# A token-routed expert stage: TensorE's program written out for 64 blocks, and the expert's number read at another place

## The chip, the cores and the metric

The kernel runs on one core of a Trainium2 chip. The core has five engines, each with its own program and its own sequencer: TensorE (matmuls, PE in the profile; its weight loads are PEld), VectorE (DVE), ScalarE (ACT), GpSimd (POOL) and SyncE (SP, which issues transfers). Engines wait for each other by semaphores. The metric is device time in microseconds (us) of one execution. Before the change the median of three runs was 1094.83 us (1093.09 to 1096.40).

## The reference, cut to what matters

The whole model embeds 32 images (36 patches and a class row each) and 32 texts (77 tokens through four gated convolution and state-space layers) into 32 x 114 rows of 256 numbers, adds a causal attention and then a mixture of experts. The change lies in the mixture of experts alone:

```
logits = jnp.einsum('bsd,ed->bse', x, w_router)          # 8 experts
top_vals, top_idx = jax.lax.top_k(logits, 2)
rw = jax.nn.softmax(top_vals, axis=-1)
gate = jnp.einsum('bsd,efd->ebsf', x, w_gate)            # 256 -> 512, per expert
up = jnp.einsum('bsd,efd->ebsf', x, w_up)
h = jax.nn.silu(gate) * up
y = jnp.einsum('ebsf,edf->bsed', h, w_down)              # 512 -> 256
sel = jnp.take_along_axis(y, top_idx[..., None], axis=2)
out = jnp.sum(rw[..., None] * sel, axis=2)               # then a layer norm
```

The reference computes all experts for all rows. The kernel computes only the two chosen ones: 3648 rows x 2 choices are sorted by expert into 64 blocks of 128 rows, each block of one expert.

## The kernel before, in words

Every engine's program was written by hand; no planner sets an order. In order of time there are the embedding, four text layers, the attention with the router (whose indirect transfers sort the rows by expert into `xrows`), then the experts' stage from about 698 us to 1044 us of the span, and a tail in which the sums are read back from `yrows`, normalized and stored.

In the experts' stage a block j goes through these steps. SyncE loads its 128 rows from `xrows` into one of two buffers `x_g[k]`, two blocks ahead. TensorE turns them (`turn_block`, two transposes at L1621). ScalarE makes the upper half `x_hi` (L1026) and a plain copy (L1028), VectorE the lower half `x_lo` (L2157): products are split into upper and lower halves for precision. TensorE then runs `gate_up`: it reads the number `e` of the block's expert from the table `expert_i` into a register (`value_load`, L1625; in the trace a TENSOR_LOAD with register operations and a check behind it), takes the columns of the gate's and up's weights that belong to `e`, and does ten matmuls at L1631 to L1640 (the last runs in two passes). ScalarE applies silu to the gate (L1033), VectorE multiplies by the up product (`hidden`, L2129, which raises the semaphore `f_hh`). TensorE turns the result (`turn_hidden`, four transposes at L1646, after waiting for `f_hh`), ScalarE makes its upper half (L1044), VectorE its lower half (`lower_hidden`, L2151, which raises `ht_lower`). TensorE multiplies by the down weights (`down`, twelve matmuls at L1657 to L1659, after `ht_lower` and after the halves of the down weights, which VectorE (L2135) and GpSimd (L1269) make for each block). ScalarE weights the rows (L1052) and GpSimd adds them to `yrows` by an indirect transfer (L1262).

TensorE's order interleaves neighbouring blocks. Its step j is: gate and up of j, transposes of the rows of j + 1, down of j - 1, transposes of the hidden rows of j. The expert's number is read at the head of gate and up, thus behind the hidden transposes of the preceding block. Blocks 0, 1, 2 and 63 are written out; blocks 3 to 62 run in a loop of 30 turns over two blocks, an odd one and an even one (L1674). Inside the loop the semaphores' thresholds depend on the loop's counter and are computed in registers. VectorE, ScalarE and GpSimd loop over four blocks, SyncE over two; on VectorE every odd block has one operation more (L2162). Below, "odd half" is the stretch of a pair that begins with the row transposes behind gate and up of an odd block.

Of the kernel before, what the change touches and what calls it, by code (L numbers as in the profile page):

```python
# [41 lines left out]
EXPERTS, FFN = 8, 512  # L42
# [3 lines left out]
BLOCKS = FULL_BLOCKS + EXPERTS - 1  # L46
# [41 lines left out]
class Chain:  # L88
# [11 lines left out]
    def wait(self, n):  # L100
        self.eng.wait_ge(self.sem, self.base + n)
# [82 lines left out]
def build(nc, patches, patches_tail, tokens, tok_w, tok_b, cls, pos_enc, tok_emb, pos_emb, w_in, w_b, w_c, w_out,  # L184
          small, ln_gb, wqk, wv, bv, rel_bias, w_gate, w_up, w_down, ffn_gb, consts, out):
    ctx = ExitStack()
    with ctx:
        def sb(name, shape, dt=F32):
            return ctx.enter_context(nc.sbuf_tensor(name, shape, dt))
# [37 lines left out]
        expert_i = sb("expert_i", [P, BLOCKS], I32)  # L227
# [527 lines left out]
        def _(act):  # L755
# [101 lines left out]
            def upper_weights(k):  # L857
                act.wait_ge(ld_ffn, 32 * (k // 2 + 1))
                hi, _, raw = FFN_HALVES[k]
                act.activation(hi, raw, ACT.Copy).then_inc(w_upper, 1)  # L860
# [441 lines left out]
        def _(pe):  # L1302
# [313 lines left out]
            def turn_block(j, k, turn_):  # L1616
                pe.wait_ge(x_in[k], turn_ * 16 + 16)
                wait(pe, f_raw, j)
                wait(pe, f_low, j)
                for d in range(DC):  # L1620
                    mm = pe.transpose(bank[2][:, d * P:(d + 1) * P], x_g[k][:, d * P:(d + 1) * P], ident)  # L1621
                mm.then_inc(f_tr, 1)

            def gate_up(j, k):
                e = pe.value_load(expert_i[0:1, bass.ds(j, 1)], min_val=0, max_val=EXPERTS - 1)  # L1625
                cols = bass.ds(e * FFN, FFN)
                pe.wait_ge(f_trc, j + 1)
                wait(pe, f_silu, j)
                for d in range(DC):
                    for w in (wg_hi, wg_lo):  # L1630
                        pe.matmul(bank[0][:, :], x_hi[:, k, d, :], w[:, d, cols], start=(d == 0 and w is wg_hi), stop=False)  # L1631
                pe.wait_ge(f_low, j + 1)
                for d in range(DC):
                    mm = pe.matmul(bank[0][:, :], x_lo[:, k, d, :], wg_hi[:, d, cols], start=False, stop=(d == DC - 1))  # L1634
                mm.then_inc(f_gm, 1)
                wait(pe, f_hh, j)
                pe.wait_ge(f_raw, j + 1)
                for x, w in ((x_lo, wu_hi), (x_hi, wu_hi), (x_hi, wu_lo)):
                    pe.matmul(bank[1][:, :], x[:, k, 0, :], w[:, cols], start=(x is x_lo), stop=False)  # L1639
                pe.matmul(bank[1][:, :], x_raw[k], wu_s[:, cols], start=False, stop=True).then_inc(f_um, 1)  # L1640

            def turn_hidden(j, k):
                pe.wait_ge(f_hh, j + 1)
                wait(pe, ht_lower, j)
                for c in range(FC):
                    mm = pe.transpose(bank[3][:, c * P:(c + 1) * P], f_h[:, c * P:(c + 1) * P], ident)  # L1646
                mm.then_inc(f_hm, 1)

            def down(j, k):
                pe.wait_ge(ht_lower, j + 1)  # L1650
                wait(pe, f_yc, j - 1)
                for c in range(FC):
                    if c < DOWN_CUT:
                        pe.wait_ge(wd_lower, j * DOWN_CUT + c + 1)
                    else:
                        pe.wait_ge(wd_lower_pool, j * (FC - DOWN_CUT) + c - DOWN_CUT + 1)
                    pe.matmul(bank[4 + k][:, 0:D], ht_hi[:, c, :], wd_half[c][:, 0, :], start=(c == 0), stop=False)  # L1657
                    pe.matmul(bank[4 + k][:, 0:D], ht_hi[:, c, :], wd_half[c][:, 1, :], start=False, stop=False)  # L1658
                    pe.matmul(bank[4 + k][:, 0:D], ht_lo[:, c, :], wd_half[c][:, 0, :], start=False, stop=(c == FC - 1))\  # L1659
                        .then_inc(f_dm, 1)  # L1660

            def expert_step(j, k, turn_):
                gate_up(j, k)
                turn_block(j + 1, 1 - k, turn_)
                down(j - 1, 1 - k)
                turn_hidden(j, k)

            turn_block(0, 0, 0)
            gate_up(0, 0)
            turn_block(1, 1, 0)  # L1670
            turn_hidden(0, 0)
            expert_step(1, 1, 1)
            expert_step(2, 0, 1)
            with pe.Fori(1, BLOCKS // 2 - 1) as pair:  # L1674
                expert_step(pair * 2 + 1, 1, pair + 1)
                expert_step(pair * 2 + 2, 0, pair + 1)
            gate_up(BLOCKS - 1, 1)
            down(BLOCKS - 2, 0)
            turn_hidden(BLOCKS - 1, 1)
            down(BLOCKS - 1, 1)  # L1680

# [606 lines left out]
```

## Time and profile before

| what | value |
|---|---|
| median of three runs | 1094.83 us |
| profiled execution | 1095.01 us |
| its span, first to last instruction | 1093.2 us |
| TensorE's mean granted clock | 0.938 of full speed |
| busy: PE, DVE, ACT, POOL | 86%, 78%, 65%, 64% |
| chain that ended last, by engine | PE 68%, DVE 11%, POOL 6%, DMA 5%, issue 4% |
| transfers of instructions | queue 8: 35 packets, 0.57 MB; queue 14: 40 packets, 0.33 MB |

Busy time counts an engine's own operations. What a sequencer does by itself (register operations, branches, waits) isn't counted as busy; it can be asked for by line, and then stands under PEldq for TensorE. Ends of matmuls are modelled, so the distance from one start to the next is the safer reading. "Idle before" names the operation whose semaphore is taken to have ended a wait; "issue" is a wait for nothing that the profile shows.

### The profile page before, as it was taken

How to read it: one execution, taken by the hardware profiler on the slowest of the kernel's cores; microseconds unless marked ns; L12 is line 12 of the kernel's file. 1: busy time of each engine (PE TensorE's matmuls, PEld its weight loads, DVE VectorE, ACT ScalarE, POOL GpSimd, SP SyncE). 2: the span in 40 equal slices, each digit the busy share in tenths (PEclk: the TensorE clock that was granted, in tenths of full speed). 3: DMA queues.
4: the chain of work that ended last, by engine and by line, in shares of the span. 5: the costliest groups of instructions: out<-in, count | busy, mean ns of one | idle time of the engine just before them, and what ended most of it. 6: DMA issues, size and time to landing. Idle time of an engine off the chain costs nothing.

```text
span 1093.2 us, 22635 instructions
## 1 busy us (share of the span) xinstructions
PE 942.5 (86%) x5934; PEld 822.3 (75%) x5935; DVE 856.3 (78%) x2084; ACT 711.0 (65%) x1661; POOL 698.1 (64%) x761
## 2 busy tenths in 40 slices
PE   4877999999999999998888972499999999999910
PEld 3777988999999999998666752277777777777710
DVE  1566999999999999998778767277777777777738
ACT  0466866878788878666698853166666666666633
POOL 4534867688767876898617767355666655566646
PEclk8998999999999999999999975599999999999955
DMA  9551001000100010022168226223233333323264
GB/s 271 149 149 64 2 1 69 1 1 1 68 1 2 1 25 1 11 59 58 38 206 274 68 70 228 67 45 53 48 48 53 48 48 51 51 48 53 39 151 138
DMA packets 54753, 75.50 MB, mean 69 GB/s; under 512 B 9366, under 2 KB 46996, under 8 KB 52630
## 3 DMA queue, kind: packets, MB, share of 16 engines
q1 hardware_dynamic: 32926, 49.47, 15.0%
q0 software_dynamic: 16640, 18.53, 10.2%
q10 hardware_dynamic: 5112, 6.59, 2.2%
q8 instruction: 35, 0.57, 0.2%
q14 instruction: 40, 0.33, 0.1%
HBM read 45.38 MB, written 29.14 MB: 68 GB/s over the span
## 4 chain that ended last, share of the span: by engine, by line
PE 68%; DVE 11%; POOL 6%; DMA 5%; issue 4%; ACT 3%; SPq 2%; POOLq 0%; DVEq 0%; ACTq 0%
PE bank L1339 16%; PE bank L1403 8%; PE bank L1631 7%; PE bank L1640 5%; PE bank L1639 4%; PE bank L1657 3%; PE bank L1634 3%; PE bank L1659 3%; PE bank L1658 3%; PE bank L1646 3%; DMA xtok<-in_tok_emb,tokens_s 2%; POOL xrows L1232 2%; PE bank L1387 2%; DVE arena_b L1811 1%; SPq L567 1%
## 5 line engine op out<-in xcount | busy, mean ns | idle before, releaser
L1811 DVE SCALAR_TENSOR_TENSOR arena_b<-bank,sml,arena_b 128x304 f32<-128x304 f32 (+2 forms) x384 | 194.2, 522 | 13.9 <-ACT arena_b L809 10.9
L1339 PE MATMUL bank<-xt_hi,w_hi 128*128 128x308 f32 x512 | 163.3, 319 | 4.4 <-DVE arena_b L1811 2.9
L1339 PE MATMUL bank<-x_low,w_hi 128*128 128x308 f32 x512 | 157.1, 307 | 0.0
L1339 PE MATMUL bank<-xt_hi,w_lo 128*128 128x308 f32 x512 | 157.0, 307 | 0.0
L2135 DVE TENSOR_TENSOR wd_half_a<-arena_b,wd_half_a 128x256 fp32r<-128x256 f32 x128 | 111.9, 912 | 43.7 <-ACT wd_half_c L1039 41.0
L1269 POOL TENSOR_TENSOR wd_half_b<-arena_b,wd_half_b 128x256 fp32r<-128x256 f32 x64 | 47.0, 734 | 139.3 <-ACT wd_half_b L1039 139.3
L1140 POOL TENSOR_TENSOR u_halves<-arena_b,u_halves 128x308 fp32r<-128x308 f32 x128 | 107.2, 853 | 35.7 <-ACT arena_b L821 35.5
L1134 POOL TENSOR_TENSOR y_lo<-arena_b,y_hi 128x308 fp32r<-128x308 f32 x128 | 108.0, 855 | 32.6 <-ACT y_hi L833 32.3
L1262 POOL DMA_INDIRECT yrows<-arena_a,dest_i x64 | 99.9, 1561 | 13.3 <-issue 10.1
L1339 PEld LDWEIGHTS bank<-xt_hi,w_hi 128*128 128x128 f32 x512 | 97.9, 191 | 8.3 <-DVE arena_b L1811 6.2
L1232 POOL DMA_INDIRECT xrows<-arena_b,slot_i x64 | 77.8, 1215 | 32.8 <-issue 22.6
L1339 PEld LDWEIGHTS bank<-xt_hi,w_lo 128*128 128x128 f32 x512 | 98.2, 192 | 0.0
L1339 PEld LDWEIGHTS bank<-x_low,w_hi 128*128 128x128 f32 x512 | 97.7, 191 | 0.0
L1026 ACT ACTIVATE x_hi<-bank 128x256 fp32r<-128x256 f32 x64 | 24.7, 386 | 96.9 <-PE bank L1621 96.9
L809 ACT ACTIVATE arena_b<-bank,sml 128x308 f32<-128x308 f32 x128 | 76.9, 601 | 9.2 <-PE bank L1339 4.4
L1403 PE MATMUL bank<-w_hi,y_hi 128*128 128x256 f32 (+1 forms) x320 | 82.1, 283 | 0.0
L1403 PE MATMUL bank<-w_lo,y_hi 128*128 128x256 f32 (+1 forms) x320 | 81.7, 282 | 0.0
L1819 DVE SCALAR_TENSOR_TENSOR bank<-arena_b,sml,bank 128x308 f32<-128x308 f32 x128 | 68.2, 534 | 13.6 <-PE bank L1388 12.9
L827 ACT ACTIVATE arena_b<-bank 128x308 f32<-128x308 f32 x128 | 53.8, 421 | 29.5 <-PE bank L1339 29.1
L833 ACT ACTIVATE y_hi<-arena_b 128x308 fp32r<-128x308 f32 x128 | 58.6, 459 | 21.4 <-DVE arena_b L1827 18.2
L2129 DVE TENSOR_TENSOR arena_b<-bank,arena_b 128x512 f32<-128x512 f32 x64 | 44.3, 692 | 34.8 <-PE bank L1640 31.8
L1640 PE MATMUL bank<-wu_s,arena_a 128*128 x128 | 66.2, 598 | 0.0
(232 smaller groups left out, 2982.8 us busy)
## 6 DMA issues: line engine op xcount, KB each, us to landing
arena_b<-xrows SPq DMA_DIRECT2D x64, 129.5 KB, 2.0
wg_raw<-in_w_gate SPq DMA_DIRECT2D x4, 1024.0 KB, 7.5
yrows<-arena_b SPq DMA_DIRECT2D x1, 3648.0 KB, 18.7
h_all<-seq SPq DMA_DIRECT2D x8, 448.0 KB
w_raw<-in_w_in SPq DMA_DIRECT2D x3, 1024.0 KB, 5.1
arena_b<-in_w_down SPq DMA_DIRECT2D x3, 1024.0 KB, 8.7
wu_raw<-in_w_up SPq DMA_DIRECT2D x2, 1024.0 KB, 7.2
wu_s<-in_w_up SPq DMA_DIRECT2D x2, 1024.0 KB, 7.7
```

Of the source, the lines that this page charges most:

```text
L809: act.activation(u[s % 2][:, c, :], x_bank(c)[:, 0:GT], ACT.Identity, bias=SML(W_CB + s // GROUPS * FC + c), scale=conv_w(s // GROUPS, c, ...
L1134: pool.tensor_tensor(y_half(y_lo, s, c), y_full[:, c, :], y_half(y_hi, s, c).bitcast(F32), ALU.subtract)\
L1140: pool.tensor_tensor(u_halves[s % 2][:, 1, c, :], u[s % 2][:, c, :], u_halves[s % 2][:, 0, c, :].bitcast(F32), ALU.subtract).then_inc(pool ...
L1232: pool.indirect_dma_start(xrows, bass.IndirectOffsetOnAxis(ap=to, axis=0), a_x[g % ROW_SETS][:, b, :], None).then_inc(x_sent[g % ROW_SETS] ...
L1262: pool.indirect_dma_start(yrows, bass.IndirectOffsetOnAxis(ap=dest_i[:, m:m + 1], axis=0), f_y[m % 2], None, compute_op=ALU.add).then_inc( ...
L1339: mm = pe.matmul(out_, in_half(w, layer, d, slice(c * P, (c + 1) * P)), x[:, d, :], start=(k == 0), stop=(k == len(pairs) - 1))
L1403: return pe.matmul(out_tile(j), y[:, c, PAIR_AT[j]:PAIR_AT[j] + PAIR_ROWS[j]], out_half(w, s // GROUPS, c), start=False, stop=stop, skip_g ...
L1631: pe.matmul(bank[0][:, :], x_hi[:, k, d, :], w[:, d, cols], start=(d == 0 and w is wg_hi), stop=False)
L1640: pe.matmul(bank[1][:, :], x_raw[k], wu_s[:, cols], start=False, stop=True).then_inc(f_um, 1)
L1811: dve.scalar_tensor_tensor(acc[:, :, back_:TXT], x[:, :, 0:TXT - back_], conv_w(s // GROUPS, c, tap), acc[:, :, back_:TXT], ALU.mult, ALU. ...
L1819: dve.scalar_tensor_tensor(y1, u[s % 2][:, c, :], SML(W_D + s // GROUPS * FC + c), y1, ALU.mult, ALU.add)\
L2135: dve.tensor_tensor(wd_half[c][:, 1, :], wd_s[c][:, bass.ds(e * D, D)], wd_half[c][:, 0, :].bitcast(F32), ALU.subtract).then_inc(wd_lower, 1)
```

## The change

TensorE's loop and its written-out head and tail are replaced by one Python loop over all 64 blocks, which writes every block out in the program. The expert's number becomes a value that is read by a function of its own, with a constant address, and passed to `gate_up`. It is read ahead of the hidden transposes of the preceding block rather than behind them. The sequence of TensorE's matmuls and transposes, their operands and what their semaphores wait for stay as they were; the thresholds are constants now. The programs of the other engines are the same.

```diff
-            def gate_up(j, k):
-                e = pe.value_load(expert_i[0:1, bass.ds(j, 1)], min_val=0, max_val=EXPERTS - 1)
+            def expert_of(j):
+                return pe.value_load(expert_i[0:1, j:j + 1], min_val=0, max_val=EXPERTS - 1)
+
+            def gate_up(j, k, e):
                 cols = bass.ds(e * FFN, FFN)
                 pe.wait_ge(f_trc, j + 1)
                 wait(pe, f_silu, j)
...
-            def expert_step(j, k, turn_):
-                gate_up(j, k)
-                turn_block(j + 1, 1 - k, turn_)
-                down(j - 1, 1 - k)
-                turn_hidden(j, k)
-
             turn_block(0, 0, 0)
-            gate_up(0, 0)
-            turn_block(1, 1, 0)
-            turn_hidden(0, 0)
-            expert_step(1, 1, 1)
-            expert_step(2, 0, 1)
-            with pe.Fori(1, BLOCKS // 2 - 1) as pair:
-                expert_step(pair * 2 + 1, 1, pair + 1)
-                expert_step(pair * 2 + 2, 0, pair + 1)
-            gate_up(BLOCKS - 1, 1)
-            down(BLOCKS - 2, 0)
+            for j in range(BLOCKS):
+                e = expert_of(j)
+                if j:
+                    turn_hidden(j - 1, (j - 1) % 2)
+                gate_up(j, j % 2, e)
+                if j + 1 < BLOCKS:
+                    turn_block(j + 1, (j + 1) % 2, (j + 1) // 2)
+                if j:
+                    down(j - 1, (j - 1) % 2)
             turn_hidden(BLOCKS - 1, 1)
             down(BLOCKS - 1, 1)
```

## Rows read from the trace of the kernel before

**Rows 1.** Page: busy us of each engine (share of the span), records.

```profile
PE 942.5 (86%) x5934; PEld 822.3 (75%) x5935; DVE 856.3 (78%) x2084; ACT 711.0 (65%) x1661; POOL 698.1 (64%) x761
```

**Rows 2.** Busy time by stretch: PE, PEld, DVE, ACT, POOL, then clock, DMA share, GB/s.

```profile
740.00:1020.00 280.00, 279.05 (x1536) 219.12 (x1535) 214.18 (x450) 176.19 (x476) 167.37 (x159) 1.00 0.31 50
```

**Rows 3.** Timeline of PE, two blocks: start us, duration us, line, operation.

```profile
805.62 0.38 PE L1621 MATMUL bank<-cst,arena_b 128*128 128x128 f32 x2
805.75 0.36 PE L1657 MATMUL bank<-wd_half_a,ht_hi 128*128 128x256 f32 x1
...
807.27 0.60 PE L1646 MATMUL bank<-cst,arena_b 128*128 128x128 f32 x4
807.70 0.49 PE L1631 MATMUL bank<-wg_hi,x_hi 128*128 x1
...
810.74 0.38 PE L1621 MATMUL bank<-cst,arena_b 128*128 128x128 f32 x2
811.02 0.38 PE L1657 MATMUL bank<-wd_half_a,ht_hi 128*128 128x256 f32 x1
...
812.54 0.60 PE L1646 MATMUL bank<-cst,arena_b 128*128 128x128 f32 x4
813.20 0.49 PE L1631 MATMUL bank<-wg_hi,x_hi 128*128 x1
...
816.24 0.38 PE L1621 MATMUL bank<-cst,arena_b 128*128 128x128 f32 x2
```

**Rows 4.** TensorE's sequencer, lines 1625, 1674: ns min/median/max, first and last start.

```profile
L1625 PEldq FUSED_REGOPS  x2: 42/96/151, 806.6 to 807.1; - x2
...
L1674 PEldq ALU_OP  x1: 32/32/32, 811.8 to 811.8; - x1
L1674 PEldq COMPARE_BRANCH  x1: 208/208/208, 811.9 to 811.9; - x1
...
L1625 PEldq TENSOR_LOAD <-expert_i x1: 299/299/299, 812.3 to 812.3; - x1
...
L1674 PEldq COMPARE_BRANCH  x1: 76/76/76, 1034.2 to 1034.2; - x1
...
L1625 PEldq TENSOR_LOAD <-expert_i x1: 301/301/301, 711.1 to 711.1; - x1
```

**Rows 5.** Timeline of DVE over the same two blocks.

```profile
805.89 0.69 DVE L2129 TENSOR_TENSOR arena_b<-bank,arena_b 128x512 f32<-128x512 f32 x1 [0.83 <-PE bank L1640]
...
810.21 0.68 DVE L2151 TENSOR_TENSOR ht_lo<-bank,ht_hi 128x512 fp32r<-128x512 f32 x1
811.01 0.69 DVE L2129 TENSOR_TENSOR arena_b<-bank,arena_b 128x512 f32<-128x512 f32 x1
...
815.02 0.68 DVE L2151 TENSOR_TENSOR ht_lo<-bank,ht_hi 128x512 fp32r<-128x512 f32 x1
```

**Rows 6.** Timeline of PE after blocks 0 and 1, written out before the loop.

```profile
706.21 0.66 PE L1646 MATMUL bank<-cst,arena_b 128*128 128x128 f32 x4 [0.43 <-DVE arena_b L2129]
707.09 0.49 PE L1631 MATMUL bank<-wg_hi,x_hi 128*128 x1 [0.22 <-issue]
...
711.75 0.60 PE L1646 MATMUL bank<-cst,arena_b 128*128 128x128 f32 x4
712.10 0.48 PE L1631 MATMUL bank<-wg_hi,x_hi 128*128 x1
```

**Rows 7.** Timeline of PE: the first and the last start of 27 periods.

```profile
736.36 0.38 PE L1621 MATMUL bank<-cst,arena_b 128*128 128x128 f32 x2
...
1022.53 0.38 PE L1621 MATMUL bank<-cst,arena_b 128*128 128x128 f32 x2
```

**Rows 8.** Page: queue 8; row loads, 740 to 1020; PE's waits, 60 to 690.

```profile
q8 instruction: 35, 0.57, 0.2%
...
arena_b<-xrows SPq DMA_DIRECT2D x52, 129.5 KB, 2.0
...
PE bank L1387 <- issue: 1.6, 4, 0.6
```

## The prediction

> **What bounds the kernel now.** I read the page's totals first [rows 1]: TensorE is busy 86% of the span, more than any other engine. Then busy time by stage [rows 2]: in the stretch that the change touches, the experts, the PE column says 279.05 of 280 us, so nothing seems to be left there. But matmuls are pipelined and their ends are modelled, so a busy PE can hide a wait. I therefore went to the timeline and compared starts with starts. [Rows 3] show one period of two blocks, from one pair of input transposes (L1621) to the next but one, 805.62 to 816.24, or 10.62 us. Between 736.36 and 1022.53 there are 27 such periods [rows 7], 10.60 us each, so the one shown is typical.
>
> Two places differ between the halves. The four transposes of L1646 take the same time in both, yet the next gate matmul (L1631) starts 0.43 us after the first of them in the half that stays inside the loop's body (807.27 to 807.70) and 0.66 us after it where the loop goes back (812.54 to 813.20). In straight code, after block 1, it is 0.35 us (711.75 to 712.10) [rows 6]. So about 0.08 and 0.3 us are lost, and the modelled ends cover both.
>
> The next view says why: the sequencer's own instructions [rows 4]. The multiply on VectorE that makes the hidden rows (L2129) ends at 805.89 + 0.69 = 806.58 and at 811.01 + 0.69 = 811.70 [rows 5]. The first thing that TensorE's sequencer does behind the transposes that wait for this product comes right after: a register operation of L1625 at 806.6, the loop's ALU_OP at 811.8. So the sequencer stands at those transposes until VectorE is done, although the down products before them keep the array busy meanwhile. Only then come the loop's compare-and-branch (208 ns; 76 ns the one time that it isn't taken), the register load of the expert's number (TENSOR_LOAD, 299 ns, at 812.3), its arithmetic and check, and the first gate matmul at 813.20: 1.4 us of sequencer work against 0.44 us of transposes and what was left of the down products.
>
> The other place is VectorE. In the odd half the multiply starts at 805.89, 0.27 after the transposes at 805.62; the last step of VectorE's chain (L2151) ends at 810.21 + 0.68 = 810.89, and the down products that wait for it start at 811.02 [rows 3, 5]. This half is set by VectorE: 5.40 us from 805.62 to 811.02. In the even half L2151 ends at 815.02 + 0.68 = 815.70, well before the transposes at 816.24, and ahead of each odd half's multiply VectorE stands idle, 0.83 us before 805.89, put down to TensorE's L1640.
>
> **The change part by part.** The matmuls, their order and their operands stay the same.
>
> *The loop goes.* Per pair the sequencer loses a compare-and-branch (0.21 us), the ALU_OP before it and the counters' updates behind it: from 811.8 to 812.3, 0.5 us of the 1.4. Thresholds that were computed in registers become constants; that work now lies under matmuls and I cost it at nothing.
>
> *The load moves ahead of the transposes.* It no longer stands behind the wait for L2129. Its cover is the down products. From the load to the first gate matmul the sequencer needs 813.20 - 812.3 = 0.9 us. How early can it start? After block 1 it started at 711.1 [rows 4], 0.65 us before the transposes at 711.75, although it stands behind them in the program; so the sequencer is ahead of the array by several matmuls, and at least by this, when nothing stops it. The same lead, counted from the end of the down products (812.54 in rows 3), puts the load at about 811.9 and the gate's matmul ready at 812.8, ahead of 812.54 + 0.36 = 812.90 when the array can take it. The bounds: with no lead at all the load starts near 812.4, the gate at 813.3, and nothing is won; with the full lead the gap is the 0.35 of straight code. I take 0.36, next to the one row that shows straight code. No other queue is passed and no DMA is issued by the moved step; behind the load on TensorE wait the transposes of L1646, for which ScalarE's upper half waits next, and these have about the same 0.1 us to spare (811.9 and a little over half of the 0.9).
>
> *What is late next.* In the odd half, where the load costs 0.08, the down products of the next block still wait for L2151. Coming 0.08 us earlier to a wait is worth nothing, so those 30 places count zero (2.4 us if VectorE were not there). In the even half VectorE has that 0.83 us to spare, more than the 0.30 that goes. So the new period is 5.40 (VectorE's half) + 1.52 (down products, 811.02 to 812.54) + 0.36 + 3.04 (gate and up, 813.20 to 816.24) = 10.32 us, against 10.60.
>
> *The start.* After block 0 the gate came 0.88 us behind the transposes (706.21 to 707.09), these having waited for VectorE, with 0.22 of it shown as "issue" [rows 6]. With the load ahead of that wait it should be near 0.36: 0.5 us.
>
> *More code.* TensorE's two blocks become 64. All records of PE and PEld are 11,869 [rows 1]; 60 blocks of 29 matmuls and 29 weight loads ran from the loop, 3,480. The rest came with the 35 packets of queue 8 [rows 8], about 240 records a packet, and the same view of 740 to 1020 has no line for that queue, so the loop fetched nothing. 58 blocks more are then 14 packets more. Upper end of what one may cost: a whole load from issue to landing, 2.0 us for a block's rows [rows 8], 28 us in all. Lower end: nothing. From 60 to 690 us TensorE ran straight code with all but a few of those packets, and its waits on "issue" are 1.6 us in total, under 0.1 a packet. I take zero, the nearest row allowing 1 us.
>
> **The sum.** 31 ends of even blocks (2 to 62) x 0.28 = 8.7, and 0.5 at the start: 9.2 us. The profiled execution took 1095.01 us (span 1093.2 and 1.8 around it), so 1085.8. The median shown is 1094.83, 0.2 below it: 1085.6. What comes after TensorE's last product starts earlier by the same 9.2.
>
> **A rule against it.** The row is the one told above: the sequencer's register operations begin at 806.6 and 811.8, right behind the ends at 806.58 and 811.70 [rows 4, 5]. The Trainium skill, *Advanced Engine Details and Errata*, section Sequencer Loop, has it otherwise: an engine's instruction is pushed into that engine's queue and waits there for its semaphores, while the sequencer goes on to read others. By that rule the load would never have stood behind VectorE, and moving it would win nothing.
>
> **The rivals.**
> *No change.* The gap after the transposes isn't the sequencer's: that its instructions follow the ends of L2129 is chance, and the gate waits for something that the change leaves alone. Then the period stays 10.60 and the time 1094.8. The skill's section above would lead there. For it: no view names the releaser of the gate's matmul. Against it: two coincidences within 0.1 us, and the straight code after block 1, which has the same waits without the gap.
> *Twice the gain.* VectorE's chain in the odd half gets shorter once TensorE's timing shifts, and TensorE alone sets the pace: both halves 0.14 + 1.52 + 0.36 + 3.04 = 5.06, the period 10.12, 31 x 0.48 + 0.5 = 15.4 us won, 1079.4. Against it: that chain starts 0.27 us after TensorE's transposes before and after the change, and nothing in it is touched.
> *Slower.* TensorE's sequencer stands at a fetch of code at each of the 14 block boundaries of its program. The gain is used up from 9.2 / 14 = 0.66 us each; at 2.0 us each the time is 1085.6 + 28 = 1114. For it: indirect and direct transfers share the DMA engines with the fetches in this stretch, and the lead of the sequencer is only about a microsecond. Against it: the 1.6 us of waits on issue in some 630 us of straight code.
>
> **How the numbers follow.** The forecast has 0.74, no change 0.12, twice the gain 0.07, slower 0.07. The forecast's own range goes from 1083.2 (the 2.4 us of the odd halves come too) to 1090 (half the gain: the lead is shorter than after block 1, or fetches cost a few tenths each). Together with no change it holds 0.86 when it reaches from 1082 to 1095. A measurement of this kernel can tell about 0.3%, 3.3 us, from no change; faster by more than that are the forecast and twice the gain, 0.81; within it 0.12; slower 0.07.
>
> **What would show it.** In the profile of the changed kernel: L1631 starts 0.35 to 0.37 us after the first L1646 at every block; no compare-and-branch on TensorE; the expert's load starts before L2129 has ended; periods from L1621 to the next but one of about 10.32; in every even block the down products still start 0.13 us after L2151's end, now 0.37 rather than 0.28 after the transposes; queue 8 with about 49 packets and no new waits on "issue". The forecast is wrong if the gap stays near 0.6 (the cause wasn't the sequencer), if the down products of even blocks no longer wait for VectorE, or if gaps appear every three or four blocks at changing lines, which would be the fetches.

## The result: 1080.8 us, and where it went in the profile after

The changed kernel took 1080.81 us (median of 4 runs, 1078.76 to 1082.08) against 1093.96 us (4 runs, 1092.88 to 1096.40) for the kernel before on the same chip: a ratio of 0.9875, with a 95% interval of 0.9851 to 0.9899. The forecast was 1085.6 us with a range from 1082, so the change won more than was thought. Most of the gain came by the foretold mechanism; the rest came from a term that the forecast had put at nothing. In three later comparisons, on three chips, the kernel before had medians of 1092.73 (16 runs), 1092.43 (11) and 1092.50 us (11).

In the changed kernel some lines have other numbers: the gate is L1633 to L1636 (L1631 to L1634 before), the up product L1641 and L1642, the hidden transposes L1648 (L1646), the down products L1659 to L1661 (L1657 to L1659); on VectorE the multiply is L2124 (L2129), the last step L2146 (L2151), the extra addition L2157 (L2162), the lower down weights L2130 (L2135). First the page (span; busy us by engine with share and count; the queue that brings code) and the stretch that [rows 2] showed:

```profile
span 1078.6 us, 22303 instructions
PE 931.0 (86%) x5934; PEld 820.6 (76%) x5934; DVE 853.4 (79%) x2084; ACT 711.0 (66%) x1661; POOL 700.2 (65%) x761
q8 instruction: 51, 0.84, 0.3%
740.00:1020.00 280.00, 280.00 (x1590) 225.48 (x1589) 223.09 (x468) 182.87 (x493) 173.84 (x165) 1.00 0.33 52
```

TensorE is as "busy" as before, and the granted clock in the stretch is 1.00 as before; what changed is the count: 1590 records of matmuls in the same 280 us, 1536 before. The time went out of the experts' stage: from the first row transposes to the first down product of the last block 343.91 us before, 331.74 us after, so 12.2 us of it. The tail gave 0.6 us back (51.1 to 51.7 us), and 2.95 us came from ahead of the stage, of which the last section tells.

The timeline of PE over a period of two blocks, to be laid beside [rows 3]; behind it the first and the last start of 28 periods, beside [rows 7]; at its end the start after block 0, beside [rows 6]:

```profile
793.09 0.38 PE L1621 MATMUL bank<-cst,arena_b 128*128 128x128 f32 x2
793.41 0.39 PE L1659 MATMUL bank<-wd_half_a,ht_hi 128*128 128x256 f32 x1
...
794.94 0.60 PE L1648 MATMUL bank<-cst,arena_b 128*128 128x128 f32 x4
795.30 0.48 PE L1633 MATMUL bank<-wg_hi,x_hi 128*128 x1
...
798.31 0.38 PE L1621 MATMUL bank<-cst,arena_b 128*128 128x128 f32 x2
798.45 0.37 PE L1659 MATMUL bank<-wd_half_a,ht_hi 128*128 128x256 f32 x1
...
799.96 0.60 PE L1648 MATMUL bank<-cst,arena_b 128*128 128x128 f32 x4
800.31 0.48 PE L1633 MATMUL bank<-wg_hi,x_hi 128*128 x1
...
803.32 0.38 PE L1621 MATMUL bank<-cst,arena_b 128*128 128x128 f32 x2
803.64 0.38 PE L1659 MATMUL bank<-wd_half_a,ht_hi 128*128 128x256 f32 x1
...
731.70 0.38 PE L1621 MATMUL bank<-cst,arena_b 128*128 128x128 f32 x2
...
1018.10 0.38 PE L1621 MATMUL bank<-cst,arena_b 128*128 128x128 f32 x2
...
703.10 0.66 PE L1648 MATMUL bank<-cst,arena_b 128*128 128x128 f32 x4 [0.64 <-DVE arena_b L2124]
703.51 0.48 PE L1633 MATMUL bank<-wg_hi,x_hi 128*128 x1
```

From the hidden transposes to the gate it is 0.36 us in one half (794.94 to 795.30) and 0.35 in the other (799.96 to 800.31); before it was 0.43 and 0.66. After block 0 it is 0.41 in place of 0.88. These are the foretold numbers. The period isn't: (1018.10 - 731.70) / 28 = 10.23 us, where 10.32 was forecast. The missing 0.09 lies in the half that VectorE holds. Its rows, beside [rows 5]:

```profile
793.36 0.69 DVE L2124 TENSOR_TENSOR arena_b<-bank,arena_b 128x512 f32<-128x512 f32 x1
...
797.35 0.68 DVE L2146 TENSOR_TENSOR ht_lo<-bank,ht_hi 128x512 fp32r<-128x512 f32 x1
798.58 0.69 DVE L2124 TENSOR_TENSOR arena_b<-bank,arena_b 128x512 f32<-128x512 f32 x1 [0.55 <-PE bank L1642]
...
800.86 1.78 DVE L2130 TENSOR_TENSOR wd_half_a<-arena_b,wd_half_a 128x256 fp32r<-128x256 f32 x2 [0.69 <-ACT wd_half_c L1039]
802.57 0.41 DVE L2157 TENSOR_TENSOR h_all<-h_all,arena_a 114x256 f32 x1
802.91 0.68 DVE L2146 TENSOR_TENSOR ht_lo<-bank,ht_hi 128x512 fp32r<-128x512 f32 x1
```

VectorE's last step ends at 802.91 + 0.68 = 803.59 and the down products start at 803.64. That is 0.05 us; before it was 0.13 (810.89 to 811.02). Taken to the weight load of that product, the means over the odd halves are 0.053 and 0.131. VectorE's chain itself is what it was, 5.00 us from the start of the multiply to the end of the last step in both kernels.

### The profile page after: what moved, and what is told of

The parts are those of the page before. It is cut to its first block, busy times and chain, and to the rows that moved or that the text cites. A ratio compares the mean times of both kernels' runs of the same rounds, so it can differ in the third digit from the quotient of the medians.

```text
span 1078.6 us, 22303 instructions
## 1 busy us (share of the span) xinstructions
PE 931.0 (86%) x5934; PEld 820.6 (76%) x5934; DVE 853.4 (79%) x2084; ACT 711.0 (66%) x1661; POOL 700.2 (65%) x761
## 4 chain that ended last, share of the span: by engine, by line
PE 69%; DVE 8%; POOL 8%; DMA 5%; issue 4%; ACT 3%; SPq 2%; POOLq 0%; DVEq 0%; ACTq 0%
PE bank L1339 17%; PE bank L1403 8%; PE bank L1633 6%; PE bank L1642 5%; PE bank L1641 4%; PE bank L1659 3%; PE bank L1636 3%; PE bank L1661 3%; PE bank L1660 3%; PE bank L1648 3%; POOL xrows L1232 2%; DMA xtok<-in_tok_emb,tokens_s 2%; PE bank L1387 2%; SPq L567 1%; POOL xtok L1102 1%
## 5 line engine op out<-in xcount | busy, mean ns | idle before, releaser
L2130 DVE TENSOR_TENSOR wd_half_a<-arena_b,wd_half_a 128x256 fp32r<-128x256 f32 x128 | 111.8, 912 | 43.8 <-ACT wd_half_c L1039 39.0
L1262 POOL DMA_INDIRECT yrows<-arena_a,dest_i x64 | 99.9, 1561 | 13.6 <-issue 10.4
L1642 PE MATMUL bank<-wu_s,arena_a 128*128 x128 | 66.0, 597 | 0.0
L2124 DVE TENSOR_TENSOR arena_b<-bank,arena_b 128x512 f32<-128x512 f32 x64 | 44.3, 692 | 22.8 <-PE bank L1642 22.4
```

Source lines behind the costliest of these rows:

```text
L1262: pool.indirect_dma_start(yrows, bass.IndirectOffsetOnAxis(ap=dest_i[:, m:m + 1], axis=0), f_y[m % 2], None, compute_op=ALU.add).then_inc( ...
L2130: dve.tensor_tensor(wd_half[c][:, 1, :], wd_s[c][:, bass.ds(e * D, D)], wd_half[c][:, 0, :].bitcast(F32), ALU.subtract).then_inc(wd_lower, 1)
```

## The experiments

All times are set beside the kernel before on the same chip; its medians stand above. "Stage" is again the stretch from the first row transposes to the first down product of the last block; the first block's step alone differs by 0.9 us between run 4 and the kernel before, whose periods agree, so periods are the firmer measure. "Response" is the time from the end of VectorE's last step to the weight load of the first down product in the odd half (the modelled start of the product itself comes 0.00 to 0.03 us later), and "gap" the distance from the first weight load of the hidden transposes to that of the gate, 0.43 us where the two follow without a hole. Periods and gaps are means over the blocks from 7 on.

**1. Written out, the read left where it was.** The changed kernel with one line moved:

```diff
             for j in range(BLOCKS):
-                e = expert_of(j)
                 if j:
                     turn_hidden(j - 1, (j - 1) % 2)
+                e = expert_of(j)
                 gate_up(j, j % 2, e)
```

> TensorE's program is written out for all 64 blocks, but the expert's number is read behind the preceding block's hidden transposes, as in the kernel before. Theory (what counted is the register work and the branch, since with constants about 0.85 us lie between the load and the gate, and the down products and transposes cover that): the gate starts 0.35 to 0.37 us after the first hidden transpose in every steady pair, the period of two blocks is 10.23 us as in the changed kernel, and only the start after block 0 is some 0.4 us later: about 0.4 us above the changed kernel, 1081.2. Rival (the place of the load carries a good part): the gap stays at 0.43 or more, the period is 10.3 or more, the time 1083.5 or more.

It took 1085.2 us, ratio 0.9933 (0.9909 to 0.9956): period 10.33, stage 335.15 us, and gaps of 0.52 and 0.56 where 0.43 was expected. My theory fell; the place of the read is worth 3.4 us of the stage even without a loop. The sequencer's rows of the read, beside [rows 4] (form, ns min/median/max, first and last start), from the stretch of 740 to 1020 us: the changed kernel, then this one:

```profile
L1625 PEldq TENSOR_LOAD <-expert_i x55: 296/300/312, 742.3 to 1018.3; - x55
```

```profile
L1625 PEldq TENSOR_LOAD <-expert_i x55: 295/504/656, 740.0 to 1018.9; - x55
```

The same instruction takes anything from 0.30 to 0.66 us here. Of the 56 blocks 7 to 62, it took under 0.4 us at 21, and there the gap was 0.43: nothing was lost, as the theory had it. Where it took 0.6 or more (18 blocks) the gap was 0.65. And the trace shows what it meets. One read, and the bytes per second of the DMA engines in 40 slices of 801.0 to 802.5 us (0.0375 us each):

```profile
L1625 PEldq TENSOR_LOAD <-expert_i x1: 629/629/629, 801.4 to 801.4; - x1
```

```profile
GB/s 0 0 0 0 0 0 0 0 0 0 0 0 0 55 137 109 82 55 0 82 27 55 137 55 137 27 191 0 246 55 109 164 218 191 164 110 191 109 191 137
q0 software_dynamic: 115, 0.11, 70.2%
```

The first packets, in the fourteenth slice, come at about 801.5, 0.1 us after the read has begun. They are all of queue 0, GpSimd's scatter of the finished rows (L1262). Over the blocks: a read that began 0.03 to 0.13 us ahead of the first packet took 0.56 to 0.66 us, one that began 0.3 us ahead and was over in time took 0.30, and in the kernel before, where it began 0.25 us and more behind the first packet, 0.30 again. Run 8 tests this.

**2. The move alone, with the loop kept.**

```diff
...
             def expert_step(j, k, turn_):
-                gate_up(j, k)
+                e = expert_of(j)
+                turn_hidden(j - 1, 1 - k)
+                gate_up(j, k, e)
                 turn_block(j + 1, 1 - k, turn_)
                 down(j - 1, 1 - k)
-                turn_hidden(j, k)
...
```

> The loop over two blocks stays, turned so that a step begins with the read of the expert's number, then the hidden transposes of the preceding block; thresholds stay in registers. Theory (in the changed kernel 0.08 us of each pair came from the register operation between VectorE's signal and the first down product, and 0.03 from register work in gate and up): the gap to the gate shrinks to 0.36 to 0.40 even here, the down products of the odd half still start 0.13 us after VectorE's last step ends, the period is 10.31 to 10.34 us as it was forecast for the change, and the time is 3 us above the changed kernel, near 1084. Rival (the branch itself is what costs, wherever the load stands): the gap at the loop's end stays 0.5 or more, the period 10.45 or more, the time 1089 or more.

1083.65 us, ratio 0.9910 (0.9877 to 0.9943): 9.1 us below the kernel before, where the forecast's sum was 9.2. The period is 10.31, the gaps 0.42 and 0.43, the response 0.130, the stage 334.09 us. This is the forecast's arithmetic, its period to a hundredth, from half of the change: the compare-and-branch does no harm once it and the read lie beside the down products. So the remaining 2.35 us of stage (334.09 to 331.74; 0.08 us of each period) belong to the written-out code.

**3 and 4. The order of the waits ahead of the down products.** In the kernel before the threshold of a wait was computed by a register operation at that point of the program. It is this one, behind the end of VectorE's last step at 810.89 and ahead of the product at 811.02; by the semaphores that the trace records with it, the wait for VectorE's signal is its own:

```profile
L1654 PEldq FUSED_REGOPS  x1: 42/42/42, 810.9 to 810.9; - x1
```

Here VectorE's signal is waited for last; run 3 has this on top of run 2, run 4 on top of the kernel before:

```diff
             def down(j, k):
-                pe.wait_ge(ht_lower, j + 1)
                 wait(pe, f_yc, j - 1)
+                pe.wait_ge(wd_lower, j * DOWN_CUT + 1)
+                pe.wait_ge(ht_lower, j + 1)
                 for c in range(FC):
-                    if c < DOWN_CUT:
+                    if 0 < c < DOWN_CUT:
...
```

> As the run with the loop kept and the load moved, and besides the down products wait for the halves of the down weights first and for VectorE's hidden half last, so that no register operation stands behind that last signal. Theory: the first down product of the odd half starts 0.05 us after VectorE's last step ends rather than 0.13, the period is 10.24 to 10.26, the time within 1 us of the changed kernel, near 1081.5. Rival (the 0.08 us came from the code being straight, not from the register operation): 0.13 and 10.32 as without it.

> The kernel before with nothing but the order of the down products' waits changed, as in the run before. Theory (in the even half the gate's start is set by the sequencer, which is released by VectorE's multiply and not by the down products): the down products start 0.08 us earlier, the gap to the gate grows by the same 0.08, the period stays 10.60, the time 1094. Rival (each of the two losses is paid by itself): period 10.52, time 1091.5.

Run 3: 1083.78 us, 0.9911 (0.9879 to 0.9944), period 10.28, response 0.115. The theory failed in the main: 0.05 and 10.24 to 10.26 were expected. The order of waits counts for 0.015 us of the response, not for 0.08. In its trace VectorE's signal is now awaited by an EVENT_SEMAPHORE instruction of the sequencer, 51 ns long, and the weight load comes behind it. Run 4: 1092.95 us, 1.0002 (0.9987 to 1.0017), period 10.59, response 0.115: no change, as expected, but no test of the theory either. The response moved by 0.016 us and not by 0.08, and so small a change the rival would hardly show in the period; run 10 decides that question.

That gave a narrower theory: what costs is that VectorE's signal is taken by an instruction of the sequencer, of whichever kind, instead of by the weight load itself.

**5. The changed kernel with run 3's order of waits.** The edit to `down` is the one above.

> The changed kernel, with one thing more: in front of the down products the waits are put in another order (result copied out, first lower weight, then VectorE's last step ht_lower), in straight code. Theory: what the straight code won beyond the moved read is that VectorE's signal is awaited by the weight load itself and no longer by an instruction of TensorE's sequencer ahead of it. With this order the sequencer should await it again: 0.11 to 0.12 us from the end of VectorE's last step to the first down product in the odd half (0.053 in the changed kernel), a period of two blocks of 10.28 to 10.30 us, and 1082.5 us (1080.8 and 30 x 0.06). Rival: straight code with constant thresholds is itself what is quicker, in any order of the waits: 0.05 us, 10.23 us, 1080.8 us.

1083.16 us, 0.9906 (0.9885 to 0.9926): 2.35 us above the changed kernel by the medians of two comparisons; period 10.29, which is 0.064 longer, response 0.116, which is 0.063 longer, stage 333.93 us. The theory held. VectorE's last step, the sequencer's wait and the first down products of one odd half:

```profile
804.39 0.68 DVE L2147 TENSOR_TENSOR ht_lo<-bank,ht_hi 128x512 fp32r<-128x512 f32 x1
```

```profile
L1654 PEldq EVENT_SEMAPHORE  x1: 51/51/51, 805.1 to 805.1; - x1
```

```profile
804.82 0.38 PE L1621 MATMUL bank<-cst,arena_b 128*128 128x128 f32 x2
805.22 0.36 PE L1660 MATMUL bank<-wd_half_a,ht_hi 128*128 128x256 f32 x1
```

The signal comes at 805.07, the wait's instruction is at 805.1, the product at 805.22. In the changed kernel the wait's instruction in front of the same products had run long before and held only the other two signals. In the trace's records VectorE's semaphore stands with the weight load of L1659 there, and with the EVENT_SEMAPHORE in run 5. The row of the changed kernel:

```profile
L1656 PEldq EVENT_SEMAPHORE  x1: 51/51/51, 801.8 to 801.8; - x1
```

It is there at 801.8, and the signal that came last, at 803.59, was answered in 0.05.

**6 and 7. Is the odd half still VectorE's?** Two different edits that relieve it. Run 6 moves the extra addition behind the last step, into the even blocks; run 7 moves VectorE's own read of the expert's number to the head of its step:

```diff
                 lower_down(j)
-                if k == 1:
-                    add_bias(pair)
                 lower_hidden(j)
+                if k == 0:
+                    add_bias(pair)
```

```diff
-            def lower_down(j):
-                e = dve.value_load(expert_i[0:1, bass.ds(j, 1)], min_val=0, max_val=EXPERTS - 1)
+            def lower_down(j, e):
...
                 k = m % 2
+                e = dve.value_load(expert_i[0:1, bass.ds(j, 1)], min_val=0, max_val=EXPERTS - 1)
                 hidden(j, k)
...
-                lower_down(j)
+                lower_down(j, e)
```

> The changed kernel, with VectorE's extra addition (one image's bias) moved from the odd blocks, ahead of the last step that TensorE waits for, to the even blocks, behind that step. Theory: in the changed kernel VectorE still holds the odd half, and by no more than the 0.18 us by which the first down product comes later behind the row transposes than in the other half. Then both halves become 5.01 to 5.04 us, the period 10.03 to 10.08, and the time 1075 to 1076.5 us (30 x 0.15 to 0.20 less than 1080.8). Rival: VectorE's idle time ahead of the odd half's multiply (0.55 us) only moves, the even half becomes the held one, the period stays at 10.2 or more and the time within 1 us of 1080.8.

> The changed kernel, with VectorE's own read of the expert's number moved to the head of its step, ahead of the multiply, so that its sequencer no longer stands at it for about 0.7 us between two operations. Theory (VectorE holds the odd half, and by 0.2 us at most): its chain from multiply to last step gets about 0.6 us shorter in both halves, the odd half is no longer held, period 10.03 to 10.08 us, 1075 to 1076.5 us, as with the addition moved. Rival: the idle time is a wait for ScalarE's first upper half of the down weights, which the profile names as releaser; then the chain is shortened by 0.1 us at most and the period is 10.13 or more, 1078 us or more.

Run 6: 1074.65 us, 0.9835 (0.9811 to 0.9859), period 10.04. Run 7: 1074.45 us, 0.9832 (0.9811 to 0.9854), period 10.03. Both theories held for the period; the times lie 0.4 and 0.6 us below what was expected. Both kernels beat the changed one, by 6 us. In run 7 the row transposes come every 5.01 us, and VectorE waits for TensorE in both halves:

```profile
791.57 0.38 PE L1621 MATMUL bank<-cst,arena_b 128*128 128x128 f32 x2
...
796.58 0.38 PE L1621 MATMUL bank<-cst,arena_b 128*128 128x128 f32 x2
...
801.60 0.38 PE L1621 MATMUL bank<-cst,arena_b 128*128 128x128 f32 x2
```

```profile
791.84 0.69 DVE L2124 TENSOR_TENSOR arena_b<-bank,arena_b 128x512 f32<-128x512 f32 x1 [1.16 <-PE bank L1642]
...
796.85 0.69 DVE L2124 TENSOR_TENSOR arena_b<-bank,arena_b 128x512 f32<-128x512 f32 x1 [1.17 <-PE bank L1642]
```

The odd half's chain got 1.15 us shorter (5.00 to 3.85), not the 0.6 that I expected; the last section says why.

**8. Does the scatter make the read dear?** Run 1 with GpSimd's scatter held until ScalarE has also made the upper half of the next block's hidden rows (`after_` is j + 2, and 64 at the last block):

```diff
                 pool.wait_ge(f_yc, j + 1)
                 pool.wait_ge(f_dest, j + 1)
+                pool.wait_ge(ht_upper, after_)
```

> Written out for all blocks with the expert's number read behind the hidden transposes (as in the run with the unrolling alone), and GpSimd's scatter of the finished rows made to wait for one more event of ScalarE (the upper half of the next block's hidden rows), some 0.5 us later. Theory: behind the transposes the read costs something only because it collides with the first packets of that scatter, about 0.1 us after its start, and then takes 0.6 us in place of 0.3. With the scatter later the read takes 0.30 us at every block, the gate follows the first hidden transpose after 0.43 us (by weight loads, back to back), the period is 10.23 us and the time 1081.3 us (0.5 at the start of the stage behind the changed kernel). Rival: the place of the read itself costs; then period 10.33 and 1085 us as with the unrolling alone.

```profile
L1627 PEldq TENSOR_LOAD <-expert_i x54: 296/349/622, 743.4 to 1015.2; - x54
```

1081.27 us, 0.9895 (0.9871 to 0.9918). The median read takes 0.35 us in place of 0.50; over the whole stage 9 of them took over 0.45 us, in run 1 it was 34. The period is 10.25 and the gaps 0.44 and 0.48. The scatter moved less than I meant it to, so some reads still meet it, but the time came where the theory put it, and the rival's 1085 is excluded. A later scatter, which changes nothing in TensorE's program, took 0.08 us off each period and 2.5 us off the stage; the medians differ by 3.9 us, of which the profiled executions show 1.3 ahead of the stage.

**9 and 10. What the parts are worth to each other.** Run 7's edit on the loop of run 2, and on the kernel before:

> TensorE's loop over two blocks kept, its read of the expert's number moved ahead of the hidden transposes (as in the run with the move alone), and VectorE's own read moved to the head of its step. Theory: written-out code is worth something only where VectorE holds the odd half, by the quicker answer to its last step (0.05 us in place of 0.13). With VectorE early in both halves that is worth nothing: period 10.03 us as with written-out code, and 1074.5 to 1075.5 us. Rival: the thresholds that the loop computes in registers delay the matmuls at other places too, once nothing else holds them: period 10.08 us or more, 1076.5 us or more.

> The kernel before, with VectorE's read of the expert's number moved to the head of its step and nothing else. Theory: in the kernel before, both halves are set by TensorE's sequencer, from VectorE's multiply to the next gate (1.12 us in the odd half, 1.50 in the even one), then gate and up (3.04) and 0.27 and 0.69 to the end of the next multiply: 5.12 + 5.50 = 10.62. The down products that wait for VectorE's last step lie beside that, so an earlier last step wins nothing: period 10.60 us and 1092 to 1092.5 us, no change. Rival: the stalls add up (VectorE's hold in one half and the sequencer in the other, as the forecast had them); then without VectorE's hold the period is 10.03 and the 0.08 and 0.30 us of the sequencer, 10.41 us, and the time 1086.5 to 1087.5 us.

Run 9: 1076.28 us (1073.56 to 1077.41), 0.9848 (0.9831 to 0.9865), period 10.027 and gaps 0.43, the same as run 7 to the thousandth. The theory held for the period. The medians, from two chips, differ by 1.8 us, and 1076.28 is above the range that the theory gave; the profiled executions differ by 1.4 us in the first block's step alone (7.16 against 5.76 us from the first gate to the second). The busy time by stretch shows it in its granted clock (behind the five engines; DMA share and GB/s follow), for run 7 and then run 9:

```profile
701.00:703.00 2.00, 1.36 (x6) 0.56 (x6) 0.79 (x2) 0.65 (x3) 0.00 (x0) 1.00 0.00 0
```

```profile
703.00:705.00 2.00, 2.00 (x4) 0.76 (x4) 0.00 (x0) 0.00 (x0) 0.00 (x0) 0.50 0.00 0
```

Run 7's TensorE had its full 2.4 GHz by 701 us, 5 us after the first row transposes; run 9's was still at 1.2 GHz at 705, 7 us after its own. In the other ten traces, loop or straight code, that first step takes 6.7 to 7.6 us, so run 7's is the exception, and the difference doesn't speak against the loop. Whether it is so in the other executions isn't seen.

Run 10: 1098.75 us, 1.0065 (1.0048 to 1.0082), *slower* than the kernel before, by 6 us. VectorE's last step ended 0.9 and 1.7 us ahead of the down products, and nothing was won by it, which speaks for the theory that TensorE's sequencer sets both halves. The loss neither side had. The rows of the read, of the stretch, and of one gap:

```profile
L1625 PEldq TENSOR_LOAD <-expert_i x52: 297/312/637, 739.7 to 1016.0; - x52
740.00:1020.00 280.00, 268.06 (x1498) 213.51 (x1497) 162.75 (x441) 172.65 (x466) 163.54 (x156) 1.00 0.31 49
```

```profile
722.42 0.38 PE L1621 MATMUL bank<-cst,arena_b 128*128 128x128 f32 x2
...
733.06 0.38 PE L1621 MATMUL bank<-cst,arena_b 128*128 128x128 f32 x2
...
799.06 0.60 PE L1646 MATMUL bank<-cst,arena_b 128*128 128x128 f32 x4
800.11 0.49 PE L1631 MATMUL bank<-wg_hi,x_hi 128*128 x1 [0.45 <-issue]
```

The first periods are the expected ones: 733.06 - 722.42 = 10.64. Then, from about 766 us on, the read of the even half slides onto the scatter's first packets, takes 0.45 to 0.64 us, and the gap opens to 1.05 us (799.06 to 800.11), shown now as "issue". The period becomes 10.84. From 788 us on that read takes 0.28 us more than in the kernel before, and the period is 0.27 us longer. It is the collision of run 1 once more, reached from another side.

## Why the prediction was right, and where it was wrong

*The cause.* Right. The gap behind the hidden transposes was the sequencer's, standing at the transposes until the multiply was done. Run 1 adds a stronger sign: left behind them in straight code, the read begins 0.06 us after the multiply's end at every block. The rule that spoke against it (the Trainium skill, *Advanced Engine Details and Errata*, section Sequencer Loop: the engine's instruction waits in its queue, and others are read meanwhile) isn't what these rows show for a register operation or load behind an instruction whose semaphore is missing: there the measurement decides. Run 2, with the loop kept, put a price on it.

*The load's cover and the 0.28 us per pair.* Right. 0.36 was taken and 0.35 to 0.36 measured; the lead was enough at every block. With this alone (run 2) the period is 10.31 against a forecast of 10.32, and the gain 9.1 us against 9.2.

*The start.* Right: 0.47 us (0.88 to 0.41), forecast 0.5.

*Thresholds become constants, "work under matmuls, I cost it at nothing".* This is the step that failed. It looked at the time that the register operations take, which is hidden, and not at what they wait for. One of them stood in front of the down products holding the wait for VectorE's signal, and the weight load came only behind it. In the changed kernel the weight load holds that wait. The response fell from 0.13 to 0.05 us on the one chain that set the odd half: 30 times 0.08 is 2.4 us. Run 5, which does nothing but reorder the waits so that the sequencer holds this one, gives 0.063 of the 0.078 us back, and 0.064 us of each period, 1.9 us in all. The forecast's low edge, 1083.2, allowed for 2.4 us more too, but from the gaps of the odd halves; these did close and won nothing (run 2), so that the two sizes agree is chance.

*"5.40, VectorE's half".* The size was 0.07 too large for the same reason: of the 5.40, 0.27 and 5.00 are VectorE's and 0.13 was TensorE's answer, which the change shortened to 0.05 (798.31 to 803.64 is 5.33). That VectorE would hold the odd half of the *new* kernel was right (runs 6 and 7). That it held it in the kernel before was not: run 10 took that hold away and the first periods stayed at 10.64, against 10.60 before.

*More code.* Right: 51 packets on queue 8 where about 49 were expected, and no new wait on "issue" on PE from 690 to 1030 us.

*The level.* The sum was set against 1094.83, the median of three runs; 11 to 16 runs give 1092.4 to 1092.7. If that is the truer level, 2.3 of the 4.8 us between forecast and result are this, and 2.4 the response; but those runs belong to other comparisons, and beside the result itself the median of four is 1093.96. In the profiled execution one instruction, far from the change, was 2.4 us longer than in any other trace (below); that it explains the level of the three runs is only argued, since one of them alone has a trace, and since the stage starts anywhere from 695.2 to 699.3 us in the eleven traces without that long instruction (698.1 in the kernel before).

*The rivals.* "Twice the gain" named 1079.4 us, close to the result, but not by its mechanism: VectorE's chain did not get shorter and still held its half; TensorE alone sets the pace only in runs 6, 7 and 9. "Slower" found no fetch. What cost time in runs 1 and 10 is another thing that the forecast didn't weigh, the read of a register on top of the scatter.

*What would show it.* Three signs of the list failed, all by the shorter response: "the down products still start 0.13 us after L2151's end" (0.05), their start 0.37 us after the transposes (803.32 to 803.64 is 0.32), and the period of 10.32 (10.23). The first was the one to watch, and it names the failed step.

## What to carry to other kernels

Where one engine waits for another on the critical chain, look at which instruction holds the wait: one of the sequencer's own in front of the work answered 0.06 to 0.08 us later here than the weight load itself, at every turn. A register load belongs where it is released early and clear of a scatter's first packets; here it took 0.30 us there and up to 0.66 on top of them. And before pricing a stall in one half of a loop, ask whether another chain would end as late: a hold that lies beside the bound wins nothing when it goes (the first periods of run 10), and 6 us once the bound has gone (run 7).

## What the runs showed of the hardware that was not expected

*A register load has no fixed price.* It took 0.30 us alone, and up to 0.66 us when the first packets of GpSimd's scatter arrived while it was under way (runs 1, 8 and 10). The first read of the stage takes 0.49 to 0.50 us in every trace, with no scatter packet within 3 us; why, no run shows. Which resource the two share, no run here shows. The Trainium skill, *DMA: Bandwidth & Descriptors*, section Latency and other measured facts, gives a `tensor_load` a floor of about 600 ns; the traces here have it at half of that outside the collisions and that first read, and the measurement decides.

*VectorE and GpSimd slow each other.* The lower down weights on VectorE, over the stretch of 740 to 1020 us (busy us, mean ns of one | idle before), in the changed kernel and in run 7:

```profile
L2130 DVE TENSOR_TENSOR wd_half_a<-arena_b,wd_half_a 128x256 fp32r<-128x256 f32 x110 | 98.1, 930 | 38.2 <-ACT wd_half_c L1039 35.6 <-ACT wd_half_b L1039 2.6
```

```profile
L2129 DVE TENSOR_TENSOR wd_half_a<-arena_b,wd_half_a 128x256 fp32r<-128x256 f32 x112 | 42.7, 422 | 0.2 <-ACT wd_half_a L1039 0.2
```

The same operation takes 0.93 us where it runs beside GpSimd's lower weights and 0.42 where it is mostly done before they begin. In run 7 the extra addition lies beside them in its place, and takes 0.96 us at 799.12 where it took 0.41 in the changed kernel (802.57). Twice 0.51 less and 0.55 more make 0.47 us, the part of run 7's shortening that I had not foreseen. The level of the profile before has the same look: one VectorE instruction in the text layers, and GpSimd's next to it, in the kernel before and in the changed one, whose program is the same there:

```profile
137.55 3.92 DVE L1761 TENSOR_TENSOR arena_b<-arena_b,tab_s 114x1216 f32<-114x1216 f32 x1
```

```profile
136.08 2.49 POOL L1134 TENSOR_TENSOR y_lo<-arena_b,y_hi 128x308 fp32r<-128x308 f32 x3
```

```profile
137.27 1.45 DVE L1756 TENSOR_TENSOR arena_b<-arena_b,tab_s 114x1216 f32<-114x1216 f32 x1
```

```profile
135.77 3.66 POOL L1134 TENSOR_TENSOR y_lo<-arena_b,y_hi 128x308 fp32r<-128x308 f32 x3
```

Once VectorE needs 3.92 us and GpSimd's three 2.49, once it is 1.45 and 3.66: one of the two is held up, and not always the same one. VectorE's starts 0.16 us ahead of GpSimd's last here and 0.11 there. In the eleven traces taken after that of the kernel before, it is always VectorE that is quick (1.45 to 1.48). What decides it was not tried; a lead of 0.16 us with a quick VectorE stands in run 6 too, so the start alone doesn't.
